# Second retention: products by halves, one output product, and an inverse root woven into the expert sum

**Trace summary.** The page is one execution under the profiler, slowest core; times in us unless marked ns, Lnnn a source line. Parts: engine busy times, 40 slices in busy tenths (PEclk is TensorE's granted clock), DMA queues, the critical chain, the costliest instruction groups (busy, mean ns, idle before and its releaser), DMA issues. The chain is left out here.

```text
span 1386.8 us, 33973 instructions
## 1 busy us (share of the span) xinstructions
PE 1150.3 (83%) x10118; PEld 1039.5 (75%) x10119; DVE 917.9 (66%) x2697; ACT 706.8 (51%) x1621; POOL 764.0 (55%) x1070
## 2 busy tenths in 40 slices
PE   7999988995189999748999999961999999999900
PEld 6888888884189999626767777750999999999900
DVE  4788778874366666436888887642766666666546
ACT  2343443342166666434666665431666666666525
POOL 0266676667538887810366665575244444444467
PEclk9999999997589999969999998865999999999955
DMA  8121112010233333232231120012221111111156
GB/s 254 39 60 52 38 42 69 27 32 31 62 101 100 100 99 99 69 113 78 84 105 61 61 88 28 25 39 75 55 56 53 53 56 57 54 53 54 33 182 195
DMA packets 81527, 101.70 MB, mean 73 GB/s; under 512 B 15154, under 2 KB 59698, under 8 KB 81010
## 3 DMA queue, kind: packets, MB, share of 16 engines
q1 hardware_dynamic: 55730, 60.96, 15.6%
q0 software_dynamic: 17280, 35.69, 7.9%
q10 hardware_dynamic: 8448, 4.20, 1.1%
HBM read 60.93 MB, written 44.11 MB: 76 GB/s over the span
## 5 line engine op out<-in xcount | busy, mean ns | idle before, releaser
L1066 POOL DMA_INDIRECT expert_out<-e_ysb,e_idx x284 | 284.6, 1002 | 91.7 <-issue 83.2
L1226 PE MATMUL banks<-e_x_hi,e_w_hi 128*128 128x256 f32 x852 | 254.9, 299 | 0.5 <-DVE e_h L1197 0.2
L1226 PE MATMUL banks<-e_x_lo,e_w_hi 128*128 128x256 f32 x852 | 242.5, 285 | 0.0
L1226 PE MATMUL banks<-e_x_hi,e_w_lo 128*128 128x256 f32 x852 | 242.5, 285 | 0.0
L1238 PE MATMUL banks<-w_dn,e_h 128*128 x1704 | 213.6, 276 | 0.0
L1238 PEld LDWEIGHTS banks<-w_dn,e_h 128*128 128x128 f32 x1704 | 203.4, 193 | 0.0
L1197 DVE TENSOR_TENSOR e_h<-banks,e_sgl 128x512 f32<-128x512 f32 x213 | 146.2, 687 | 76.8 <-PE banks L1226 76.7
L1092 ACT ACTIVATE e_sgl<-banks 128x512 f32<-128x512 f32 x213 | 127.3, 598 | 120.6 <-PE banks L1226 110.5
L1226 PEld LDWEIGHTS banks<-e_x_hi,e_w_hi 128*128 128x128 f32 x852 | 164.2, 193 | 5.5 <-issue 1.4
L1226 PEld LDWEIGHTS banks<-e_x_lo,e_w_hi 128*128 128x128 f32 x852 | 164.8, 193 | 0.0
L1226 PEld LDWEIGHTS banks<-e_x_hi,e_w_lo 128*128 128x128 f32 x852 | 164.2, 193 | 0.0
(11 more groups left out here) (275 smaller groups left out, 2596.4 us busy)
## 6 DMA issues: line engine op xcount, KB each, us to landing
e_xg<-scattered SPq DMA_DIRECT2D x142, 130.0 KB, 2.1
b_cy<-expert_out SPq DMA_DIRECT2D x32, 256.0 KB, 3.0
f_y<-expert_out SPq DMA_DIRECT2D x32, 256.0 KB, 3.0
expert_out<-e_ysb,e_idx POOLq DMA_INDIRECT x284, 2.3
a_xb<-in_x SPq DMA_DIRECT2D x16, 256.0 KB, 2.9
out<-f_x ACTq DMA_DIRECT2D x16, 256.0 KB, 2.4
scattered<-in_spare SPq DMA_DIRECT2D x2, 1040.0 KB, 6.3
scattered<-in_spare SPq DMA_DIRECT2D x16, 130.0 KB, 2.7
```

Of the source, the lines that this page charges most:

```text
L1066: nc.gpsimd.indirect_dma_start(out=expert_out, out_offset=bass.IndirectOffsetOnAxis(ap=idx[d.slot][:, i:i + 1], axis=0), in_=ysb[d.slot][: ...
L1226: mm = nc.tensor.matmul(banks[bank_of(j, c)][:, i * ROWS:(i + 1) * ROWS], w_[c.slot][:, g, f:f + P], x_[c.slot][:], start=(k == 0), stop=( ...
```

**Old kernel.**

- median of 3 runs: 1383.52 us (1380.52 to 2332.78)
- profiled execution: 1388.76 us, span 1386.8 us
- PE busy: 1150.3 us (83%)
- VectorE (DVE) busy: 917.9 us (66%)
- GpSimd (POOL) busy: 764.0 us (55%)
- ScalarE (ACT) busy: 706.8 us (51%)
- TensorE's granted clock, mean: 0.908

**Reference program.**

```python
def _msr_forward(x, Wq, Wk, Wv, W1, W2, gn_w, gn_b):        # the second retention
    B, S, _ = x.shape
    xh = x.reshape(B, S, HEADS, HEAD)                       # 8 heads of 16
    q = jnp.einsum('bshd,hde->bshe', xh, Wq)
    k = jnp.einsum('bshd,hde->bshe', xh, Wk)
    v = jnp.einsum('bshd,hde->bshe', xh, Wv)
    D = _decay_mask(S, _gammas())
    scores = jnp.einsum('bnhd,bmhd->bhnm', q, k) * D[None]
    ret = jnp.einsum('bhnm,bmhd->bnhd', scores, v)
    mu = jnp.mean(ret, axis=-1, keepdims=True)
    var = jnp.var(ret, axis=-1, keepdims=True)
    ret = (ret - mu) * jax.lax.rsqrt(var + EPS)
    ret = ret.reshape(B, S, HIDDEN) * gn_w + gn_b
    gated = x @ W1
    out = gated * jax.nn.sigmoid(gated) + ret
    return out @ W2

x = L0_attn_x                                               # (16, 512, 128) float32
x = _layernorm(x + _L0_attn_ref(x, ...))                    # first retention, 4 heads
x = _layernorm(x + _L0_ffn_ref(x, ...))                     # 8 experts, top 2, F = 256
x = _layernorm(x + _L1_attn_ref(x, ...))                    # _msr_forward above
x = _layernorm(x + _L1_ffn_ref(x, ...))                     # 8 experts, top 2, F = 512
```

**Change tried.** The products for q, k and the gate are made from two halves of each operand in the one-pass format: high times high, high times low, low times high. ScalarE writes the high half of the transposed input, GpSimd the low one, and the halves of the weights are made once at the start. The gate's product moves behind the first scores. VectorE multiplies the normed output by its weight and then adds bias and gate, so that one product with the output weights is left in place of two and of a product that added the bias. The links of the inverse root alternate with the eight links of the expert sum, ahead of the second masked scores; before, the root stood ahead of them and the sum behind them.

```diff
--- before.py
+++ after.py
@@ -71,10 +71,16 @@
     def start(self, eng, t):
         self.eng, self.t, self.k = eng, t, 0
 
-    def link(self, ins):
+    def made(self, ins):
         self.k += 1
         ins.then_inc(self.sem, 1)
+
+    def ready(self):
         self.eng.wait_ge(self.sem, self.t.n * self.per + self.k)
+
+    def link(self, ins):
+        self.made(ins)
+        self.ready()
 
     def end(self):
         assert self.per in (0, self.k)
@@ -190,17 +196,36 @@
                 self.y = sb(name + "_y", [P, n])
                 self.chain = Chain(sem(name + "_chain"))
 
-            def compute(self, dve, v, t):
-                L = self.chain.link
+            def begin(self, dve, v, t):
                 self.chain.start(dve, t)
                 nc.vector.tensor_scalar(self.half[:], v[:], -0.5, None, ALU.mult)
-                L(nc.vector.tensor_scalar(self.bits[:], v[:].bitcast(I32), 1, None, ALU.arith_shift_right))
-                L(nc.vector.tensor_scalar(self.y[:].bitcast(I32), self.bits[:], -1.0, float(0x5F3759DF),
-                                          ALU.mult, ALU.add))
+                self.chain.made(nc.vector.tensor_scalar(self.bits[:], v[:].bitcast(I32), 1, None, ALU.arith_shift_right))
+
+            def estimate(self):
+                self.chain.made(nc.vector.tensor_scalar(self.y[:].bitcast(I32), self.bits[:], -1.0, float(0x5F3759DF),
+                                                        ALU.mult, ALU.add))
+
+            def square(self):
+                self.chain.made(nc.vector.tensor_tensor(self.sq[:], self.y[:], self.y[:], ALU.mult))
+
+            def halved(self):
+                self.chain.made(nc.vector.tensor_tensor(self.sq[:], self.sq[:], self.half[:], ALU.mult))
+
+            def better(self):
+                self.chain.made(nc.vector.scalar_tensor_tensor(self.y[:], self.sq[:], 1.5, self.y[:], ALU.add, ALU.mult))
+
+            def compute(self, dve, v, t):
+                self.begin(dve, v, t)
+                self.chain.ready()
+                self.estimate()
                 for _ in range(self.ROUNDS):
-                    L(nc.vector.tensor_tensor(self.sq[:], self.y[:], self.y[:], ALU.mult))
-                    L(nc.vector.tensor_tensor(self.sq[:], self.sq[:], self.half[:], ALU.mult))
-                    L(nc.vector.scalar_tensor_tensor(self.y[:], self.sq[:], 1.5, self.y[:], ALU.add, ALU.mult))
+                    self.chain.ready()
+                    self.square()
+                    self.chain.ready()
+                    self.halved()
+                    self.chain.ready()
+                    self.better()
+                self.chain.ready()
                 self.chain.end()
                 assert self.chain.per == self.LINKS
 
@@ -1283,28 +1308,27 @@
                 eng.wait_ge(self.got[self.slot(t)], 16 * TOPK * self.round(t) + 16 * TOPK)
                 eng.wait_ge(self.wt_there, t.n + 1)
 
+            def first_part(self, c, t):
+                y, w, r = self.y[self.slot(t)], self.wt[self.slot(t)], self.r[self.slot(t)]
+                return nc.vector.scalar_tensor_tensor(
+                    r[:, c, :], y[:, c, :], w[:, c:c + 1],
+                    xres[:, bass.ds(t.n * CH + c, 1), :].rearrange("p o d -> p (o d)"), ALU.mult, ALU.add)
+
+            def second_part(self, c, t):
+                y, w, r = self.y[self.slot(t)], self.wt[self.slot(t)], self.r[self.slot(t)]
+                return nc.vector.scalar_tensor_tensor(r[:, c, :], y[:, CH + c, :], w[:, CH + c:CH + c + 1],
+                                                      r[:, c, :], ALU.mult, ALU.add)
+
             def sum(self, dve, t):
 
                 self.wait_loaded(dve, t)
-                y, w, r = self.y[self.slot(t)], self.wt[self.slot(t)], self.r[self.slot(t)]
+                for c in range(CH):
+                    last = self.first_part(c, t)
                 self.chain.start(dve, t)
-                for c in range(CH):
-                    last = nc.vector.scalar_tensor_tensor(
-                        r[:, c, :], y[:, c, :], w[:, c:c + 1],
-                        xres[:, bass.ds(t.n * CH + c, 1), :].rearrange("p o d -> p (o d)"), ALU.mult, ALU.add)
                 self.chain.link(last)
                 self.chain.end()
-                self.sum_second(dve, t)
-
-            def add_second(self, dve, t):
-                self.sum_second(dve, t)
-                self.norm.statistics(dve, self.r[self.slot(t)], t)
-
-            def sum_second(self, dve, t):
-                y, w, r = self.y[self.slot(t)], self.wt[self.slot(t)], self.r[self.slot(t)]
                 for c in range(CH):
-                    last = nc.vector.scalar_tensor_tensor(r[:, c, :], y[:, CH + c, :], w[:, CH + c:CH + c + 1],
-                                                          r[:, c, :], ALU.mult, ALU.add)
+                    last = self.second_part(c, t)
                 last.then_inc(self.used, 1)
                 dve.wait_ge(self.used, t.n + 1)
 
@@ -1319,11 +1343,13 @@
 
                 w_q, w_k, w_vT, c_center, w_1, w_2T, c_mean, g_w, g_b, t_q, t_k, m_head, m_par, m_blk, w_r = early
                 w_v = sb("wv", [P, P])
-                w_2, w_2g = sb("w2", [P, P]), sb("w2g", [P, P])
-                gb_hi, gb_lo = sb("gb_hi", [1, D], F32R), sb("gb_lo", [1, D], F32R)
-                ones_r = sb("ones_r", [1, P], F32R)
+                w_2 = sb("w2", [P, P])
+                hi_q, hi_k, hi_1 = sb("hi_q", [P, P], F32R), sb("hi_k", [P, P], F32R), sb("hi_1", [P, P], F32R)
+                lo_q, lo_k, lo_1 = sb("lo_q", [P, P], F32R), sb("lo_k", [P, P], F32R), sb("lo_1", [P, P], F32R)
                 xb = [sb(f"xb{i}", [P, CH, D]) for i in range(2)]
                 xT = [sb(f"xT{i}", [P, T]) for i in range(2)]
+                x_hi = [sb(f"x_hi{i}", [P, T], F32R) for i in range(2)]
+                x_lo = [sb(f"x_lo{i}", [P, T], F32R) for i in range(2)]
                 qr = [sb(f"qr{i}", [P, T]) for i in range(2)]
                 kT = [sb(f"kT{i}", [P, T]) for i in range(2)]
                 qx = [sb(f"qx{i}", [P, CH, 2, P]) for i in range(2)]
@@ -1337,7 +1363,7 @@
                 root = InverseRoot("gn", sb, sem, CH * H1)
                 yb = sb("yb", [P, T])
                 sgT = [sb(f"sgT{i}", [P, T]) for i in range(2)]
-                oT = sb("oT", [P, T])
+                oT, og = sb("oT", [P, T]), sb("og", [P, T])
                 r = sb("r", [P, CH, D])
                 comb = Combine(sb, sem, 2)
                 norm = CenteredNorm("n", sb, sem)
@@ -1352,7 +1378,7 @@
 
                 wv_mm, wv_there = sem("wv_mm"), sem("wv_there")
                 w2_mm, w2_there = sem("w2_mm"), sem("w2_there")
-                gb_mm, gb_hi_there, set_there = sem("gb_mm"), sem("gb_hi_there"), sem("set_there")
+                hi_there, lo_there, x_lo_there = sem("hi_there"), sem("lo_there"), sem("x_lo_there")
                 zero_there = sem("zero_there")
                 x2_there, x2_kept = sem("x2_there"), sem("x2_kept")
                 xT_mm, xT_ev = sem("xT_mm"), sem("xT_ev")
@@ -1364,7 +1390,7 @@
                 g_mm, sg_there = sem("g_mm"), sem("sg_there")
                 o_mm, sq_there, oc_there = sem("o_mm"), sem("sq_there"), sem("oc_there")
                 var_mm, var_there, ex_mm, oT_there = sem("var_mm"), sem("var_there"), sem("ex_mm"), sem("oT_there")
-                yb_there = sem("yb_there")
+                yb_there, t_made = sem("yb_there"), sem("t_made")
                 y_mm, r_there, x3_there, x3_kept = sem("y_mm"), sem("r_there"), sem("x3_there"), sem("x3_kept")
                 lags = [0, 1, 2, 3, 4, 5, 6]
                 first, last = 4, SEQS // 2
@@ -1398,6 +1424,11 @@
                                 router.scatter_pair(pool, e, 1, router.lg_mm, d.n + 1)
                             else:
                                 router.scatter_pair(pool, e, 1)
+                        if a:
+                            pool.wait_ge(xT_ev, a.n + 1)
+                            nc.gpsimd.tensor_tensor(x_lo[a.odd][:], xT[a.odd][:], x_hi[a.odd][:].bitcast(F32), ALU.subtract
+                                                    ).then_inc(x_lo_there, 1)
+                        if e:
                             if b:
                                 router.scatter_pair(pool, e, 2, sT_there, 4 * b.n + 4)
                             else:
@@ -1434,13 +1465,13 @@
 
                 @block.scalar
                 def _(act):
+                    act.wait_ge(s_early, n_w)
+                    for hi, w in ((hi_q, w_q), (hi_k, w_k), (hi_1, w_1)):
+                        nc.scalar.copy(hi[:], w[:]).then_inc(hi_there, 1)
                     act.wait_ge(wv_mm, 1)
                     nc.scalar.copy(w_v[:], B[0][:, 0:P]).then_inc(wv_there, 1)
                     act.wait_ge(w2_mm, 1)
                     nc.scalar.copy(w_2[:], B[1][:, 0:P]).then_inc(w2_there, 1)
```

(139 more changed lines are left out.)

**Outcome.** Slower: a run takes 1.8% more time than it did.

The changed kernel takes 1406.63 us (median of 8 runs, 1404.4 to 1411.18) against 1383.36 us: 1.0177 times the time before, 95% interval 1.0160 to 1.0195. It is slower, by 23 us. One run of the kernel before, of 2332.78 us, was far slower than all others and does not enter the ratio. The profiled execution has a span of 1404.9 us (before 1386.8 us). The profiled execution of the kernel before took 1388.76 us, 5.4 us more than the median, so the two profiles are 18 us apart and not 23 us.

What follows compares the result with a forecast made beforehand. A ring through scatter DMA, ScalarE, the root, masked scores and GpSimd, not TensorE, was taken to bound a step. About +15 us in full steps, less about 7 elsewhere, summed to +8: 1391 us, between 1372 and 1407.

Steps and rivals of the forecast that it cites:

- TensorE does not end a step: Second retention: TensorE, busy some 95% of the time, does not close the 18.5 us step, though about 1.7 us of output work goes.
- The interleave makes the masked scores 1.8 us late, and GpSimd's ring of scatters and powers 1.3 us longer: Second retention's full steps: masked scores end near 731.1 instead of 729.28; after filling GpSimd's 0.56 us pause, about 1.3 us more a step.
- GpSimd's ring of scatters and powers: Second retention: scatter DMA, ScalarE's normed rows, transposes, variance, root, masked scores, third scatter pair, powers, fourth pair; as long as a step.
- The forecast's own 4.7 us: Second retention: the root's expected time with the expert sum woven in, eight links of about 0.29 us.
- The subtraction mostly fits ahead of that wait: GpSimd in the second retention: the subtraction, 1.29 us by a like one, mostly fits before its wait for the masked scores.
- Filling, draining and set-up give back about 7 us: Outside the steps with all stages present, the shorter output product does count and gives back about 7 us.
- its +15 us: Second retention: the loss over some 12 steps with all stages present, from the longer ring and VectorE's 0.7 us extra combining.

**Why the forecast had the direction and not the size.**

The forecast was 1391 us, 8 us slower; measured were 1406.63 us, 23 us slower.

**The main cause.** The products for q and k overwrite the banks that the second masked scores read. Weaving the expert sum into the inverse root makes these scores 1.2 us late in a full step, and the output product, 1.6 us shorter, leaves TensorE idle until they end: it waits 2.6 us where it did not wait before, and in five of eight full steps its clock falls behind that wait. Neither of the two costs much alone. With the interleave alone added to the kernel before, TensorE waited 0.63 us and the kernel took 1393.64 us. With the short output product alone, halves and interleave undone, it took 1388.43 us, 1.0016 times the time before (0.9982 to 1.0050). With both, and only the halves undone, it took 1403.99 us. The halves add little to that (1406.63 us), as the low half of the input, which q's and k's products need too, is ready only 0.1 to 0.5 us behind the masked scores in the full steps.

Taking out the interleave and keeping the halves did not help, 1406.45 us, but this does not show that the low half's wait costs as much. TensorE did wait 2.55 us for the low half alone. Yet the expert sum then ran beside GpSimd's subtraction, its first half took 2.71 us instead of 1.16 us, and this lengthened VectorE's part of the step by as much. The two were not separated.

**"TensorE does not end a step": right.** With only the single output product kept, TensorE has about 1.6 us less work a step (the product runs 1.07 us instead of 2.64 us), and a full step takes 18.26 us instead of 18.29 us. The saving turned into waiting. This holds only while TensorE is not held up too long: where a filling that was too long made its products for q and k another 1.4 us late, at the high clock, a full step took 19.5 to 19.8 us instead of the changed kernel's 18.8 us.

**"The interleave makes the masked scores 1.8 us late, and GpSimd's ring of scatters and powers 1.3 us longer": right in kind.** The masked scores began 4.24 us after the variance instead of 3.04 us, 1.2 us later. (The forecast's own 4.7 us make that 1.7 us, and not 1.8 us.) GpSimd's pause of 0.56 us ahead of the powers was gone. Where the clock stayed high a full step took 18.8 us instead of 18.3 us, and with the interleave alone 18.6 to 18.8 us, so this lengthening is worth 0.5 us a step, not 1.3 us.

**"The subtraction mostly fits ahead of that wait", GpSimd's for the masked scores: right, but there is another wait.** Of its 1.27 us, 0.9 us lie ahead of the masked scores' end (726.19 to 727.07). What the forecast left out is that the products for q and k need the low half too, which comes last, at 727.46. It also left out that VectorE's instructions can be held up beside the subtraction: in the first three steps one took 1.28 us instead of 0.18 us, ahead of the masked scores.

**What was left out: the clock.** In five of the eight full steps the clock falls to 1.2 GHz behind the wait, and the step takes 19.6 to 20.0 us; where it is low from the start, the six half products follow each other every 0.42 us instead of 0.23 us. Filling the wait with 20 TensorE instructions that nothing needs brought the time from 1406.63 to 1399.66 us, and the first three steps from 61.1 to 55.2 us. In the full steps the lengthening of the ring and the clock together gave 1.1 us a step (155.9 us for eight steps instead of 147.1 us): nearly the forecast's 1.3 us, for another reason in half of it. The Trainium skill, page "TensorE: Matmul & The Clock Gate", Part 1, says that the low clock is the default and that activity releases it. The runs agree in that all full steps but one ran at a granted clock of 1.00 with the wait filled, against three of eight without. They do not in that one step, of 26.15 us, where the clock was low while TensorE was busy throughout.

**"Filling, draining and set-up give back about 7 us": the term that failed.** In the first three steps hardly anything is scattered, so no ring on GpSimd stands in the way, and the forecast counted the shorter output product as a gain there. But those steps wait for the masked scores as well, and without the ring there is more to lose. The masked scores began 2.2 us later than before, 1.1 us of it by the interleave (it alone, added to the kernel before, gives that much) and the rest by the instruction held up beside the subtraction. TensorE's wait for them between 620 and 698 us rose from 6.5 to 16.6 us, the granted clock over these steps fell from 0.97 to 0.86, and three steps took 61.1 us instead of 51.3 us. With halves and interleave undone they took 52.0 us. Up to the first variance another 4.8 us went, of which about 1.4 us lie ahead of the stage; the kernels of this study began it at times between 597.4 and 601.6 us, with the same code up to there. The last four steps did give back 5.0 us, but by luck: the traced execution of the kernel before had two long steps of 22.5 and 22.7 us at a low clock there. So where -7 us was forecast the traces show +9.5 us around the eight full steps, which lost 8.8 us; together that is 18.3 us. (The forecast took about twelve steps as full, and so counted the four draining ones with its +15 us.) The medians are 23.3 us apart, as that traced execution was a slow one of its kernel, so by an estimate (23.3 less 8.8) the term is nearer +14 us.

**What stays open.** The filled run still took 16 us more than the kernel before. Part of this is the longer ring, and 7 us of its profiled execution are one step of 26.15 us, at a low clock for much of it with TensorE busy. Steps of 21 to 23 us like it are in the trace of the kernel before as well (two of them), and none of the runs shows why the clock falls there. The traces have none to two of them, each 4 to 7 us longer than its neighbours, so a split of the loss that is finer than some 5 us is not to be trusted. Whether the halves would pay with the low half made earlier, ahead of the second scatter pair, was not tried.

**What to carry to other kernels.**

A consumer that waits for two producers has to be checked against each of them with the other one taken away; here undoing either of two changes gained next to nothing. And an experiment that takes a part out can bring a cost of its own, so its trace has to be read as well as its time: with the root put back, the sum moved beside the subtraction and lost 1.5 us a step. Shortening work on an engine that does not end the step moves its wait, and on TensorE a longer wait can cost clock behind it, so the price of a wait there is more than its length. The steps in which a pipeline fills have their own last wait; price them from their own rows and not from the full step's.

**What the runs showed of the hardware.**

A VectorE operation with two operands in SBUF that runs beside a subtraction on GpSimd is held up until about the subtraction's end. The groups of the first half of the expert sum, 698 to 840 us (count, busy us, mean ns), first of the changed kernel, where masked scores ran beside the subtraction, and then with the root put ahead of the masked scores again, where the sum did:

```profile
L1313 DVE SCALAR_TENSOR_TENSOR b_cr<-b_cy,b_cw,xres 128x128 f32<-128x128 f32 x30 | 10.4, 347 | 0.0
```

```profile
L1313 DVE SCALAR_TENSOR_TENSOR b_cr<-b_cy,b_cw,xres 128x128 f32<-128x128 f32 x28 | 18.4, 716 | 0.0
```

The mean rises from 347 to 716 ns, 1.5 us for the four of a step, but it mixes one instruction that is held up with three that are not. With the root put ahead, the first of a step's four started at 763.28, and it ended at 765.20, just behind the subtraction (763.78 to 765.05):

```profile
763.28 1.92 DVE L1313 SCALAR_TENSOR_TENSOR b_cr<-b_cy,b_cw,xres 128x128 f32<-128x128 f32 x1
```

The masked scores, which read PSUM and one operand in SBUF, took 2.36 us beside it as without it. This is as the Trainium skill says in "GPSIMD Engine Reference", section 1: GpSimd's interfaces to SBUF are shared with VectorE, with contention where a VectorE instruction has two SBUF inputs.

The low clock did not follow every wait: in the changed kernel the clock was 1.2 GHz behind a wait of 2.64 us and stayed at 2.4 GHz behind one of 2.61 us.
